# Index head weights of a sparse-attention layer: heads on partitions, then turned by four small transposes

## The chip, the core and the metric

The kernel runs on one core of one Trainium2 chip. The time is the device time of one execution in microseconds (us); less is better. The engines run side by side, each in the order of its own queue, and wait for each other on semaphores: TensorE (PE in the profile, PEld for its weight loads), VectorE (DVE), ScalarE (ACT), GpSimd (POOL), and SyncE (SP), which issues the DMAs.

## What is computed

Eight sequences of 512 tokens with 128 features pass through two blocks. The first is sparse attention with an indexer, followed by four dense experts; the second has eight experts of width 336. The part that the change touches is the indexer's head weights `wI`: four numbers for each token, which weigh the four index heads before the best 64 keys of each query are chosen.

```python
xn = rmsnorm(x, norm1_w)
qI = (xn @ idx_wq).reshape(B, S, HI, DI)        # HI = 4 index heads, DI = 64
kI = xn @ idx_wk
wI = xn @ idx_ww                                # idx_ww: 128 x 4
idx_logits = jnp.einsum('bthd,bsd->bths', qI, kI)
idx_scores = jnp.einsum('bth,bths->bts', wI, jax.nn.relu(idx_logits))
_, topi = jax.lax.top_k(idx_scores, 64)         # after the causal mask
...
h = gelu(einsum('btd,edh->beth', xn2, w1) + b1) # four experts, 512 wide
eo = einsum('beth,ehd->betd', h, w2) + b2
```

## The kernel before

**Tiling.** One batch is a sequence of 512 tokens, four tiles of 128. Every exact product is made of three matmuls: each operand is split into a high and a low part, and `product` (L1142) adds high x high, high x low and low x high in PSUM. `xt_hi` and `xt_lo` hold the normed input of a batch with features on partitions and its 512 tokens as columns.

**Order.** The program is written out by hand, one queue per engine. A body of batch b does its attention, then its 16 expert blocks (n = 0 to 15). In the attention it also ranks the keys of batch b+1, and in the expert blocks it makes the index projections of batch b+2. The lead-in does this for batches 0 and 1, with `x_front` on TensorE (L1473).

**The expert blocks.** `hidden(n)` (L1405) makes the hidden units of block n, three blocks ahead of `expert_sum(n)` (L1413). ScalarE applies the Gelu twice (L554), once into `h_hi` and once into `h_sb`; GpSimd subtracts for the low part `h_lo` (L397); `expert_sum(n)` waits for that. VectorE closes each expert of four blocks with `expert_out` (L812 to L822: two instructions, the first alone for expert 0). The close of the last expert frees a PSUM bank that the second step of the next batch's row maxima needs (`banks_free`, L1229).

**The index projections in the expert blocks.** The bank M1 first takes the transposed input (n = 9, L1172), which VectorE splits into `xt_hi` and `xt_lo`. At n = 11 TensorE makes the head weights with tokens on partitions: `index_rows` calls `token_rows`, which for each of the four token tiles takes 128 columns of `xt` as weights and the four columns of `idx_ww` as the moving operand, twelve matmuls of four columns, into M1[:, 0:16]. Right behind come project 0 into the bank V1 and project 1 into M1; project 1 waits until VectorE has copied the head weights out of M1 (`index_weights`, L748). Projects 2 and 3 stand at n = 13. ScalarE copies each projection (`parts`, L443) and VectorE puts it together (`assemble`, L741). ScalarE's copies of projects 0 and 1 stand in its queue after the Gelus of block 14, ahead of those of block 15; the copies of 2 and 3 stand after block 15. `nmT` is a buffer of four rows and 512 columns that the attention uses for row maxima (`shift_rows`, L481).

Of the kernel before, what the change touches and what calls it, by code (L numbers as in the profile page):

```python
# [19 lines left out]
F32, F32R, BF16 = mybir.dt.float32, mybir.dt.float32r, mybir.dt.bfloat16  # L20
# [4 lines left out]
P = 128  # L25
# [48 lines left out]
def build(nc, x, proj, small1, w1, w2, small2, gate, up, down, cident, cmask, clow, cexp, out):  # L74
    cmask, cexp = cmask.bitcast(BF16), cexp.bitcast(BF16)
    with ExitStack() as ctx:
# [5 lines left out]
        def sig(name, per=1):  # L82
            return Signal(ctx.enter_context(nc.semaphore(name)), per)
# [30 lines left out]

        var_ready, rstd_ready, xn_ready, xnT_ps, xnT_ready = (
            sig("var_ready"), sig("rstd_ready"), sig("xn_ready"), sig("xnT_ps"), sig("xnT_ready"))
        wi_ps, wi_ready, ki_ps, ka_ready, kb_ready = (
            sig("wi_ps"), sig("wi_ready"), sig("ki_ps"), sig("ka_ready"), sig("kb_ready"))
        NSPLIT = HI + 2 * G
# [311 lines left out]
        def _(act):  # L431
# [11 lines left out]
            def parts(b, n):  # L443
                src, hi = split_bank(n), kq_t[:, n % 4, :].bitcast(F32R)
                act.wait_ge(split_ps.sem, split_ps.at(b, n + 1))
                if n >= 4:
                    act.wait_ge(split_done.sem, split_done.at(b, n - 3))
                if HI <= n < HI + G:
                    ins = nc.scalar.activation(hi, src, ACT.Identity, bias=sm1[:, C_SPLIT + 3:C_SPLIT + 4])
                else:  # L450
                    ins = nc.scalar.copy(hi, src)
                ins.then_inc(split_hi.sem, 1)

            def index_keys(b):
                act.wait_ge(ki_ps.sem, ki_ps.at(b, 1))
                nc.scalar.copy(ka[:, :], V[:, 1, :]).then_inc(ka_ready.sem, 1)
# [61 lines left out]
            def body(b, tail, ahead, front):  # L518
                shift_rows(b, 0)
                if not ahead:  # L520
                    act.wait_ge(split_ps.sem, split_ps.at(b, NSPLIT))
                    nc.scalar.copy(ra_hi[:, :], sm2[:, 0:C_AB1]).then_inc(weights2_hi.sem, 1)
                if ahead:
                    relus(b + 1, 0)
                for g in range(G):
                    exponentials(b, g, ahead)
                    group_out(b, g)
                    if not ahead and g == 2:
                        front_route(0)
                    if ahead and g + 1 < NT:  # L530
                        relus(b + 1, g + 1, range(HI if g + 2 < NT else HI - 1))
                act.wait_ge(aoT_ps.sem, aoT_ps.at(b, 1))
                nc.scalar.copy(aoT[:, :], M0).then_inc(aoT_ready.sem, 1)
                if ahead:
                    parts(b + 1, HI)

                act.wait_ge(x2_ready.sem, x2_ready.at(b, 1))
                for i in range(NT):
                    last = nc.scalar.activation(sq[:, i, :], x2[:, i, :], ACT.Square, scale=D ** -0.5, accum_out=ms[:, i:i + 1])  # L539
                last.then_inc(ms_ready.sem, 1)  # L540
                if ahead:
                    parts(b + 1, HI + 1)
                    values_in(b + 1)
                    for n in range(HI + 2, NSPLIT - 1):
                        parts(b + 1, n)
                act.wait_ge(lg_ready.sem, lg_ready.at(b, 1))
                nc.scalar.activation(ge[:, :, :], ge[:, :, :], ACT.Exp).then_inc(ge_ready.sem, 1)

                for n in range(N1):
                    act.wait_ge(up_ps.sem, up_ps.at(b, n + 1))  # L550
                    if n >= HR:
                        act.wait_ge(down_done.sem, down_done.at(b, n - HR + 1))
                    for dst in (h_hi, h_sb):
                        last = nc.scalar.activation(dst[:, n % HR, :], S[:, n % LAG1, :], ACT.Gelu_apprx_tanh,  # L554
                                                    bias=sm1[:, C_B1 + n:C_B1 + n + 1])
                    last.then_inc(h_ready.sem, 1)
                    if ahead and n == 1:
                        parts(b + 1, NSPLIT - 1)
                    if n == WT_AT + LAG1:
                        act.wait_ge(wT_ps.sem, wT_ps.at(b, 1))  # L560
                        nc.scalar.copy(wT(b)[0:3 * E1], M0b[0:3 * E1, 0:T]).then_inc(wT_ready.sem, 1)
                    e = n - WT_AT - LAG1 - 1
                    if 0 <= e < E1:
                        act.wait_ge(se_ps.sem, se_ps.at(b, e + 1))
                        nc.scalar.copy(se_sb[:, e, :], M0).then_inc(se_ready.sem, 1)
                    if ahead and n == MASK_AT + LAG1:
                        masks_in(b + 1)
                    if not ahead and n == 3:
                        front_actor(0)
                    if not ahead and n == 8:  # L570
                        act.wait_ge(weights2_in[0].sem, 16)
                        act.wait_ge(weights2_in[1].sem, 16)
                    if not ahead and 8 <= n < 8 + len(thirds):
                        src, hi, _ = part2(*thirds[n - 8])
                        nc.scalar.copy(hi, src).then_inc(weights2_hi.sem, 1)
                    if not ahead and n == N1 - 1:
                        act.wait_ge(wT2_zero.sem, 1)
                        front_weights(0, 0)
                    if front and n == N1 - 2:
                        parts(b + 2, 0)  # L580
                        parts(b + 2, 1)
                if front:
                    parts(b + 2, 2)
                    parts(b + 2, 3)
                    index_keys(b + 2)

            for n in range(HI):
                parts(0, n)
            index_keys(0)
# [6 lines left out]
            values_in(0)  # L596
            for n in range(NSPLIT - 2, NSPLIT):
                parts(0, n)
            for n in range(HI):
                parts(1, n)  # L600
            index_keys(1)
# [539 lines left out]
        def _(pe):  # L1141
# [17 lines left out]
            def token_rows(dst, c, w):  # L1159
                for i in range(NT):  # L1160
                    t = slice(P * i, P * i + P)
                    last = product(dst[:, w * i:w * i + w], xt_hi[:, t], xt_lo[:, t], proj_hi[:, c:c + w], proj_lo[:, c:c + w])
                return last
# [9 lines left out]

            def index_rows(b):
                pe.wait_ge(xnT_ready.sem, xnT_ready.at(b, 1))
                token_rows(M1, WI, HI).then_inc(wi_ps.sem, 1)

            def index_project(b, n):
                if n == 1:
# [177 lines left out]
            def body(b, tail, ahead, front):  # L1357
# [81 lines left out]
                for n in range(N1):  # L1439
                    expert_sum(n)  # L1440
                    if n + LAG1 < N1:
                        hidden(n + LAG1)
                    if n == WT_AT:
                        pe.wait_ge(wp_ready.sem, wp_ready.at(b, 1))
                        for i in range(NT):
                            last = nc.tensor.transpose(M0b[0:3 * E1, P * i:P * i + P],
                                                       wp[:, i, :, :].rearrange("p k e -> p (k e)"), identb[:, :])
                        last.then_inc(wT_ps.sem, 1)
                    if 0 <= n - WT_AT - 1 < E1:
                        expert_spread(n - WT_AT - 1)  # L1450
                    if ahead and n == MASK_AT:
                        mask_transpose(b + 1)
                    if not ahead and n == 1:
                        pe.wait_ge(lg2_ready.sem, 1)
                        front_actor(0, 0)
                    if not ahead and n == 4:
                        front_actions(0)
                    if not ahead and n == 12:
                        front_weights(0)
                    if front:  # L1460
                        if n == 9:
                            norm_transpose(b + 2)
                        elif n == 11:
                            index_rows(b + 2)
                            index_project(b + 2, 0)
                            index_project(b + 2, 1)
                        elif n == 13:
                            index_project(b + 2, 2)
                            index_project(b + 2, 3)
# [3 lines left out]
            def x_front(b):  # L1473
                norm_transpose(b)
                index_rows(b)
                for n in range(HI):
                    index_project(b, n)
                index_keys(b)

# [186 lines left out]
```

## Time and profile before

| | us |
|---|---|
| median of 3 runs | 1572.02 |
| lowest and highest | 1570.76, 1572.73 |
| the profiled execution | 1566.88 |
| its span, first to last instruction | 1564.9 |

The profiled execution is one run of its own and lies 5.1 us under the median. Its TensorE clock was granted at 0.965 of full speed on the mean. Instructions are named by engine, line and tiles; the time that an instruction starts counts from the start of the span. In the timeline, a matmul's duration includes its passage through the array, so the next matmul starts before it ends; the chain of waits counts only the time that each adds.

### The profile page before, as it was taken

The page shows a single profiled execution, that of the slowest core. Times are in us where ns is not written, and L with a number is a line of the kernel's source. Part 1 is how long each engine was busy: PE and PEld are TensorE (multiplying, and loading weights), DVE is VectorE, ACT ScalarE, POOL GpSimd, SP SyncE. Part 2 cuts the span into 40 slices and gives each one's busy share as a digit, 9 for nine tenths or more (in the row PEclk, how much of TensorE's full clock was granted, in tenths as well). Part 3 has the DMA queues.
Part 4 walks back from the last instruction along what each step waited for, and adds up shares of the span by engine and source line. Part 5 has one row for each costly group of instructions (what it writes and reads, how often), then busy time and mean ns, then how long its engine had stood idle before and what let it go on. Part 6 is the DMA issues. An engine that isn't in the chain of part 4 may idle for free.

```text
span 1564.9 us, 21302 instructions
## 1 busy us (share of the span) xinstructions
PE 1363.6 (87%) x7281; PEld 920.4 (59%) x7360; DVE 1191.8 (76%) x2644; ACT 797.0 (51%) x1393; POOL 443.8 (28%) x355
## 2 busy tenths in 40 slices
PE   4378988998998999899899899888699999999997
PEld 3144664574475466466466556456477776767775
DVE  5878878878977987887887886636677877787785
ACT  3114654573574465465465456337355555555553
POOL 2000040050041032023005005005454554554554
PEclk9679999999999999999999999999799999999999
DMA  4000000000000000000000003000000000000000
GB/s 149 13 1 15 8 8 13 3 14 8 8 14 8 8 14 1 15 15 1 14 8 8 15 1 120 8 8 1 11 1 8 7 1 7 8 1 8 7 7 8
DMA packets 14955, 22.51 MB, mean 14 GB/s; under 512 B 7040, under 2 KB 7808, under 8 KB 14208
## 3 DMA queue, kind: packets, MB, share of 16 engines
q1 hardware_dynamic: 14848, 21.16, 4.5%
q8 instruction: 58, 0.95, 0.3%
q14 instruction: 49, 0.40, 0.1%
HBM read 10.39 MB, written 2.10 MB: 8 GB/s over the span
## 4 chain that ended last, share of the span: by engine, by line
PE 42%; DVE 35%; issue 7%; ACT 6%; DMA 4%; POOL 3%; SPq 2%; DVEq 0%; POOLq 0%; ACTq 0%
DVE nm L800 6%; DVE sc_sb L783 4%; PE S L1143 4%; DVE m L781 4%; PE S L1145 4%; PE S L1144 4%; PE S L1248 4%; PE S L1247 4%; DVE gu_sb L1097 3%; DVE sc_sb L769 3%; PE V L1143 3%; PE S L1280 3%; DVE hs_sb L1105 3%; PE S L1281 2%; POOL h_lo L397 2%
## 5 line engine op out<-in xcount | busy, mean ns | idle before, releaser
L420 POOL TENSOR_TENSOR h_lo<-hs_sb,h_hi 128x512 fp32r<-128x512 f32 x168 | 221.5, 1319 | 212.8 <-ACT h_hi L636 211.6
L493 ACT ACTIVATE scratch<-S 128x1024 f32<-128x1024 f32 (+3 forms) x256 | 174.5, 702 | 195.2 <-PE S L1281 192.3
L800 DVE TENSOR_REDUCE nm<-S 128x2 f32<-128x256 f32 (+3 forms) x256 | 201.4, 820 | 53.1 <-PE S L1248 50.9
L397 POOL TENSOR_TENSOR h_lo<-scratch,h_hi 128x512 fp32r<-128x512 f32 x128 | 165.9, 1308 | 133.1 <-ACT scratch L554 132.2
L1248 PE MATMUL S<-k_g,q_m 128*128 128x384 f32 (+3 forms) x512 | 185.9, 448 | 8.8 <-DVE nm L800 8.7
L1097 DVE TENSOR_TENSOR gu_sb<-sg_sb,S 128x512 f32<-128x512 f32 x168 | 114.8, 683 | 97.3 <-PE S L1145 59.7
L1247 PE MATMUL S<-bad,nbig 128*128 128x128 bf16 (+3 forms) x488 | 148.6, 318 | 41.7 <-DVE nm L800 19.8
L1281 PE MATMUL S<-q_m,k_g 128*128 128x256 f32 (+3 forms) x512 | 180.2, 430 | 0.0
L389 POOL TENSOR_TENSOR ve<-ms,rms_eps 128x4 f32<-128x4 f32 x8 | 1.6, 198 | 558.1 <-ACT aoT L539 558.1
L628 ACT ACTIVATE sg_sb<-S 128x512 f32<-128x512 f32 x168 | 100.3, 597 | 114.9 <-PE S L1145 114.1
L1280 PE MATMUL S<-badT,nbig 128*128 128x256 bf16 (+3 forms) x496 | 144.0, 306 | 12.8 <-DVE nm L800 7.4
L636 ACT CAST h_hi<-hs_sb 128x512 fp32r<-128x512 f32 x168 | 103.5, 616 | 99.1 <-DVE hs_sb L1105 98.9
L781 DVE MAX8 m<-sc_sb 128x8 f32<-128x128 f32 (+3 forms) x256 | 126.5, 494 | 8.3
L1247 PEld LDWEIGHTS S<-bad,nbig 128*128 128x128 bf16 x512 | 50.8, 99 | 126.0 <-DVE nm L800 44.5
L783 DVE MATCH_REPLACE8 sc_sb<-m,sc_sb 128x128 f32<-128x128 f32 (+3 forms) x256 | 121.8, 476 | 0.0
L1280 PEld LDWEIGHTS S<-badT,nbig 128*128 128x128 bf16 x512 | 49.1, 96 | 120.9 <-issue 59.7
L1105 DVE TENSOR_TENSOR hs_sb<-gu_sb,M 128x512 f32<-128x512 f32 x168 | 115.5, 687 | 5.8
L554 ACT ACTIVATE h_hi<-S,sm 128x512 fp32r<-128x512 f32 x128 | 89.9, 703 | 46.2 <-PE S L1145 44.9
L1248 PEld LDWEIGHTS S<-k_g,q_m 128*128 128x128 f32 x512 | 106.8, 211 | 0.1
L1281 PEld LDWEIGHTS S<-q_m,k_g 128*128 128x128 f32 x512 | 100.8, 200 | 0.3
L1291 PE MATMUL V<-scratch,v_aug 128*32 128x512 f32 (+3 forms) x1024 | 92.4, 445 | 0.0
L554 ACT ACTIVATE scratch<-S,sm 128x512 f32<-128x512 f32 x128 | 89.3, 698 | 0.0
(252 smaller groups left out, 3154.4 us busy)
## 6 DMA issues: line engine op xcount, KB each, us to landing
q_m<-q_g SPq DMA_DIRECT2D x128, 64.0 KB, 2.0
x_all<-in_x SPq DMA_DIRECT2D x8, 256.0 KB, 2.7
scratch<-in_w SPq DMA_DIRECT2D x2, 1024.0 KB, 5.9
q_m<-nmT SPq DMA_DIRECT2D x128, 2.0 KB, 1.7
out<-yout SPq DMA_DIRECT2D x8, 256.0 KB, 2.0
stage<-in_gate SPq DMA_DIRECT2D x1, 1344.0 KB, 5.9
stage<-in_up SPq DMA_DIRECT2D x1, 1344.0 KB, 8.7
stage<-in_down SPq DMA_DIRECT2D x1, 1344.0 KB, 12.6
```

What stands on the lines that cost most here:

```text
L397: nc.gpsimd.tensor_tensor(h_lo[:, n % HR, :], h_sb[:, n % HR, :], h_hi[:, n % HR, :].bitcast(F32), ALU.subtract).then_inc(lo_ready.sem, 1)
L420: nc.gpsimd.tensor_tensor(h2_lo[:, r, :], hs_sb[:, r, :], h2_hi[:, r, :].bitcast(F32), ALU.subtract).then_inc(lo2_ready.sem, 1)
L493: nc.scalar.activation(probs[:, e % 4, :, 0:w], S[:, 2 * p:2 * p + 2, 0:w], ACT.Exp, scale=SCALE)\
L554: last = nc.scalar.activation(dst[:, n % HR, :], S[:, n % LAG1, :], ACT.Gelu_apprx_tanh, bias=sm1[:, C_B1 + n:C_B1 + n + 1])
L781: st.add(nc.vector.max(m8[:, :], sc))
L783: st.add(nc.vector.match_replace(sc, m8[:, :], sc, MARK))
L800: nc.vector.tensor_reduce(nm[:, g, i, 2 * p:2 * p + 2], S[:, 2 * p:2 * p + 2, 0:n_i], AX.X, ALU.max, negate=True).then_inc(max_done.sem, 1)
L1105: nc.vector.tensor_tensor(hs_sb[:, slot(n, par), :], gu_sb[:, n % 2, :], M[:, spread_of(n) % 2, :], ALU.mult)\
L1247: nc.tensor.matmul(S[:, r, 0:n_i], nbig[:, :], bad[:, b % 2, i, 0:n_i], start=True, stop=False)
L1248: last = nc.tensor.matmul(S[:, r, 0:n_i], q_m[:, g % 2, r, P * i:P * i + P], k_g[:, g, 0:n_i], start=False, stop=True)
L1280: nc.tensor.matmul(S[:, r, 0:w], nbig[:, :], badT[:, j, P * j:T], start=True, stop=False)
L1281: last = nc.tensor.matmul(S[:, r, 0:w], k_g[:, g, P * j:P * j + P], q_m[:, g % 2, r, P * j:T], start=False, stop=True)
```

## The change

TensorE now makes the head weights with the heads on partitions: one product, with the four columns of `idx_ww` as weights and all 512 tokens as the moving operand, into M1[0:4, :]. ScalarE copies these four rows into `nmT`, bitcast to plain float32. TensorE turns them with four transposes of 4x128 into M1[:, 0:16], where VectorE finds them as before. Two semaphores are added, `wiT_ps` from TensorE to ScalarE and `wiT_ready` back.

In the expert blocks the product stands where the twelve matmuls stood, with project 0 behind it. The transposes stand at n = 12, after `expert_sum(12)` and `hidden(15)`, and project 1, which followed project 0, now stands after them. ScalarE's new copy stands ahead of its copies of projects 0 and 1, after the Gelus of block 14. In the lead-in the transposes stand between projects 0 and 1, and ScalarE's copy ahead of the batch's first projection.

```diff
--- before.py
+++ after.py
@@ -114,6 +114,7 @@
 
         var_ready, rstd_ready, xn_ready, xnT_ps, xnT_ready = (
             sig("var_ready"), sig("rstd_ready"), sig("xn_ready"), sig("xnT_ps"), sig("xnT_ready"))
+        wiT_ps, wiT_ready = sig("wiT_ps"), sig("wiT_ready")
         wi_ps, wi_ready, ki_ps, ka_ready, kb_ready = (
             sig("wi_ps"), sig("wi_ready"), sig("ki_ps"), sig("ka_ready"), sig("kb_ready"))
         NSPLIT = HI + 2 * G
@@ -451,6 +452,10 @@
                     ins = nc.scalar.copy(hi, src)
                 ins.then_inc(split_hi.sem, 1)
 
+            def index_rows(b):
+                act.wait_ge(wiT_ps.sem, wiT_ps.at(b, 1))
+                nc.scalar.copy(nmT[0:HI, :].bitcast(F32), M1[0:HI, :]).then_inc(wiT_ready.sem, 1)
+
             def index_keys(b):
                 act.wait_ge(ki_ps.sem, ki_ps.at(b, 1))
                 nc.scalar.copy(ka[:, :], V[:, 1, :]).then_inc(ka_ready.sem, 1)
@@ -577,6 +582,7 @@
                         act.wait_ge(wT2_zero.sem, 1)
                         front_weights(0, 0)
                     if front and n == N1 - 2:
+                        index_rows(b + 2)
                         parts(b + 2, 0)
                         parts(b + 2, 1)
                 if front:
@@ -584,6 +590,7 @@
                     parts(b + 2, 3)
                     index_keys(b + 2)
 
+            index_rows(0)
             for n in range(HI):
                 parts(0, n)
             index_keys(0)
@@ -596,6 +603,7 @@
             values_in(0)
             for n in range(NSPLIT - 2, NSPLIT):
                 parts(0, n)
+            index_rows(1)
             for n in range(HI):
                 parts(1, n)
             index_keys(1)
@@ -1173,7 +1181,14 @@
 
             def index_rows(b):
                 pe.wait_ge(xnT_ready.sem, xnT_ready.at(b, 1))
-                token_rows(M1, WI, HI).then_inc(wi_ps.sem, 1)
+                product(M1[0:HI, :], proj_hi[:, WI:WI + HI], proj_lo[:, WI:WI + HI], xt_hi[:, :], xt_lo[:, :])\
+                  .then_inc(wiT_ps.sem, 1)
+
+            def index_columns(b):
+                pe.wait_ge(wiT_ready.sem, wiT_ready.at(b, 1))
+                for i in range(NT):
+                    last = nc.tensor.transpose(M1[:, HI * i:HI * i + HI], nmT[0:HI, P * i:P * i + P].bitcast(F32), ident[0:HI, 0:HI])
+                last.then_inc(wi_ps.sem, 1)
 
             def index_project(b, n):
                 if n == 1:
@@ -1463,6 +1478,8 @@
                         elif n == 11:
                             index_rows(b + 2)
                             index_project(b + 2, 0)
+                        elif n == 12:
+                            index_columns(b + 2)
                             index_project(b + 2, 1)
                         elif n == 13:
                             index_project(b + 2, 2)
@@ -1473,7 +1490,9 @@
             def x_front(b):
                 norm_transpose(b)
                 index_rows(b)
-                for n in range(HI):
+                index_project(b, 0)
+                index_columns(b)
+                for n in range(1, HI):
                     index_project(b, n)
                 index_keys(b)
```

## Rows read from the trace of the kernel before

**Rows 1.** The page, part 1: busy us, share of the span, instructions of an engine

```profile
PE 1363.6 (87%) x7281; PEld 920.4 (59%) x7360; DVE 1191.8 (76%) x2644; ACT 797.0 (51%) x1393; POOL 443.8 (28%) x355
```

**Rows 2.** Busy time by stretch: us, PE, PEld, DVE, ACT, POOL (instructions), granted clock, DMA, GB/s

```profile
343.40:351.70 8.30, 8.30 (x43) 6.71 (x42) 4.99 (x8) 5.26 (x9) 3.84 (x3) 1.00 0.01 2
```

**Rows 3.** The chain of waits, 340 to 354 us: start, us, what

```profile
340.54 0.44 PE M L1153 x4
...
345.00 0.11 PE M L1145
...
348.01 0.23 PE S L1143
...
350.81 0.43 PE S L1143
...
351.74 0.76 DVE scratch L815
...
352.52 0.70 DVE scratch L820
```

**Rows 4.** Timeline of ScalarE and GpSimd (start, us, engine, line, instruction, [idle before])

```profile
344.50 0.68 ACT L554 ACTIVATE scratch<-S,sm 128x512 f32<-128x512 f32 x1
345.96 0.59 ACT L451 CAST kq_t<-V 128x512 fp32r<-128x512 f32 x1 [0.78 <-PE V L1145]
346.65 0.59 ACT L451 CAST kq_t<-M 128x512 fp32r<-128x512 f32 x1
348.05 0.69 ACT L554 ACTIVATE h_hi<-S,sm 128x512 fp32r<-128x512 f32 x1 [0.81 <-PE S L1145]
348.64 0.68 ACT L554 ACTIVATE scratch<-S,sm 128x512 f32<-128x512 f32 x1
...
349.39 1.29 POOL L397 TENSOR_TENSOR h_lo<-scratch,h_hi 128x512 fp32r<-128x512 f32 x1 [2.85 <-ACT scratch L554]
```

**Rows 5.** Timeline, 343.7 to 345.6 us: the products and VectorE's copy of the weights

```profile
343.72 0.17 PE L1143 MATMUL M<-proj_hi,xt_hi 128*128 128x4 f32 x1
...
344.86 0.25 PE L1145 MATMUL M<-proj_hi,xt_lo 128*128 128x4 f32 x1
...
345.22 0.17 DVE L750 COPY wi_sb<-M 128x16 f32<-128x16 f32 x1 [1.21 <-PE M L1145]
```

**Rows 6.** Timeline: four full transposes and who reads them; a copy ahead of a Gelu

```profile
331.07 0.58 ACT L565 COPY scratch<-M 128x512 f32<-128x512 f32 x1
331.55 0.70 ACT L554 ACTIVATE h_hi<-S,sm 128x512 fp32r<-128x512 f32 x1
...
340.38 0.60 PE L1153 MATMUL M<-ident,xn 128*128 128x128 f32 x4
...
341.08 0.75 DVE L732 TENSOR_SCALAR xt_hi<-M,sm 128x512 fp32r<-128x512 f32 x1 [5.34 <-PE M L1153]
```

**Rows 7.** ScalarE's groups by line: line, engine, operation, count, busy us, mean ns

```profile
L483 ACT CAST nmT<-M 4x512 fp32r<-4x512 f32 x32 | 18.0, 561 | 86.6 <-PE M L1273 86.6
```

**Rows 8.** Timeline of ScalarE in the lead-in of batch 0

```profile
30.87 1.90 ACT L435 CAST w_hi<-scratch 128x2048 fp32r<-128x2048 f32 x1 [2.42 <-DMA scratch<-in_w]
```

**Rows 9.** Busy time by stretch: the index projections of batch 1

```profile
85.70:91.40 5.70, 5.49 (x18) 4.38 (x18) 3.63 (x9) 0.70 (x2) 0.00 (x0) 0.50 0.01 1
```

**Rows 10.** Busy time by stretch: three falls of the granted clock

```profile
257.00:260.40 3.40, 3.40 (x14) 2.11 (x12) 2.18 (x3) 0.00 (x0) 0.00 (x0) 0.51 0.00 0
362.90:366.20 3.30, 3.30 (x15) 2.00 (x14) 1.77 (x3) 0.57 (x1) 0.00 (x0) 0.51 0.00 0
489.00:492.40 3.40, 3.40 (x14) 1.93 (x12) 1.97 (x3) 0.57 (x1) 0.00 (x0) 0.50 0.01 1
```

**Rows 11.** Busy time by stretch: three periods, from weight copy to weight copy

```profile
218.20:345.20 127.00, 113.88 (x676) 73.25 (x682) 102.60 (x235) 67.67 (x123) 24.29 (x20) 0.99 0.04 9
...
471.00:597.00 126.00, 113.85 (x676) 73.22 (x682) 102.46 (x235) 67.67 (x123) 24.29 (x20) 0.99 0.04 9
597.00:721.40 124.40, 112.28 (x676) 72.30 (x682) 102.41 (x235) 67.64 (x123) 24.32 (x20) 1.00 0.04 10
```

## The prediction, made before the change was run

> **What bounds the kernel now.** I read the page's busy shares first: TensorE 87% and VectorE 76% of the span [rows 1]. That is an average over stages, so I went next to the stage that holds the edit. It comes eight times, once a batch: twice in the lead-in (batches 0 and 1) and six times inside the expert stage of the batch two before (batches 2 to 7). I take the second of the six as the pattern. The busy-time table [rows 2] shows TensorE busy without a gap from 343.4 to 351.7, ScalarE for 5.26 of these 8.30 us and VectorE for 4.99. The chain of waits [rows 3] is the view to trust: it runs over TensorE's 512-column matmuls at 0.23 us each, takes in the twelve four-column products at 0.11 us, and meets its first wait only at 350.81 (the 0.43 us piece). Then it leaves TensorE for the two VectorE instructions that close the last expert (351.74, 352.52), and these free the bank for the next batch's row maxima.
>
> The reader should look hard at that 0.43 us piece. The last product of the experts, expert_sum(15), waits there for GpSimd's h_lo at 349.39, which waits for ScalarE's two Gelus of block 15 at 348.05 and 348.64 [rows 4]. So TensorE is full, but the end of the stage hangs on when ScalarE starts the Gelu of block 15. Before the change this Gelu waits for hidden(15) on TensorE. The copies of projects 0 and 1, which stand ahead of it in ScalarE's queue, are over by then: the second starts at 346.65 [rows 4].
>
> **What goes and what comes on TensorE.** Twelve products with four columns go: the first starts at 343.72 and the last at 344.86 [rows 5], and in the chain each takes 0.11 us [rows 3], 1.33 us for the twelve. (VectorE sits idle for 1.21 us ahead of its copy of their result at 345.22 [rows 5], and for the same time in the other five periods, so one of them stands for all.) In their place stand three matmuls with 512 columns at 0.233 us, 0.70 us, and four small transposes. No row shows a transpose out of four partitions into four columns. The nearest are the four full transposes of xn, 0.44 us for four in the chain, at 340.54 [rows 3]. The other neighbour is a 512-column matmul at 0.233, 0.93 us for four. I take 0.44, as the weights have the same 128 columns; half of it, 0.22, and 0.93 are the ends. TensorE thus has 1.33 - 0.70 - 0.44 = 0.19 us a batch less to do.
>
> **What moves.** Project 1 (three matmuls, 0.70 us) leaves its place behind project 0 and comes after expert_sum(12), hidden(15) and the four transposes. It waits for VectorE's copy of the turned weights, since that copy frees its bank; before, the copy was done by the time that project 0 was. Behind the waiting TensorE instruction stand expert_sum(13), projects 2 and 3, expert_sum(14) and (15) and the index keys.
>
> **Added on ScalarE.** One copy of 4x512 out of PSUM, 0.56 us by the shift copy of the same shape [rows 7]. The second Gelu of block 14 starts at 344.50 [rows 4] and lets the next in 0.58 us later (as 348.05 to 348.64), so the copy runs from 345.08 to 345.64. TensorE wants it at 346.68 (below): 1.0 us of cover, made of project 0, expert_sum(12) and hidden(15). ScalarE sat idle for 0.78 us in that place [rows 4]. I cost it at nothing; if the cover were gone, up to 0.56 us a batch would come on top.
>
> **The sum, step by step,** for this period.
> - hidden(15) left TensorE at 348.01, where expert_sum(13) begins in the chain [rows 3]. After the change this point lies 1.33 - 0.70 us earlier for the products, and 0.70 us earlier again because project 1 no longer stands ahead: 346.68.
> - Four transposes: 347.12.
> - VectorE's copy starts 0.10 us after the transposes leave TensorE (340.38 + 0.60 to 341.08 [rows 6]) and takes 0.17 us [rows 5]: over at 347.39. TensorE waits some 0.3 us here; it did not before.
> - From a release to the end of a product of three: h_lo ended at 349.39 + 1.29 = 350.68 [rows 4], and expert_sum(15), which it released, was followed by VectorE at 351.74 [rows 3], 0.04 us behind its end: 1.02 us. So project 1 is complete at 348.41.
> - ScalarE's copy of project 1 starts at 348.45, and the Gelu of block 15, next in the queue, 0.48 us later (331.07 to 331.55, a copy followed by a Gelu [rows 6]): 348.93. Before, 348.05. That is **+0.88 us**.
> - The h_lo of block 15, expert_sum(15) and the closing VectorE pair follow by the same 0.88 us. A second way to the same end comes out alike: VectorE assembles project 1, project 3 waits for that, ScalarE copies it, VectorE assembles it, and the last expert follows at some 352.6 in place of 351.74.
>
> The low end: with transposes that cost nothing and no wait at all, project 1 still follows hidden(15). 346.68 + 0.70 + 0.16 for the tail of its last matmul + 0.04 + 0.48 is 348.06, the old 348.05. So this path has no gain in it, and the low end is 0. With transposes at 0.93 us and a full 0.59 us of copy ahead of the Gelu it is 0.88 + 0.49 + 0.11 = 1.5 us, the high end. I stay at 0.88, with 0.6 to 1.1 as likely, because every other term has a row of its own.
>
> What is late next: the row maxima of the next batch wait for the last expert, and VectorE works through them in order; from there the chain goes on through VectorE and TensorE without a transfer from outside. I let the whole 0.88 us through, six times: 5.3 us.
>
> **The lead-in.** In batch 0, ScalarE waits 2.42 us for a weight transfer before the first Relu can start [rows 8]; what the edit does there is hidden, up to that much. In batch 1 the granted clock is 0.50 [rows 9], so I double the terms: 2.66 us of products go, 1.40 and 0.88 come, with 0.3 for VectorE's copy and 0.1 for the restart. Project 1, which stays directly behind, comes 0.0 to 0.2 us later. I take 0.2.
>
> **Total.** +5.5 us: from 1566.88 (the profiled execution, 1564.9 of it span) to 1572.4. The median of the runs before, 1572.02, lies 5.1 above the profiled one, and I leave that distance as it is: **1577.5**.
>
> **Rivals.** (a) TensorE is the bound and its saved slots come through. For it: TensorE without a gap in [rows 2] and the chain's twelve pieces [rows 3]. By rows, 6 x 0.19 in the expert stages and some 0.4 in the lead-in make 1.5 us: 1570.5, faster than before. It decides if the Gelu of block 15 starts by 348.05, that is if ScalarE's copy of project 1 doesn't hold it up; the order of ScalarE's queue speaks against. Chance 0.12. The Trainium skill, Perfetto Trace Analysis, section Identifying the Most-Contended Engine, says to improve the engine with the highest occupancy first, and to judge TensorE by its weight loads; these too are the fullest row of the stretch (6.71 of 8.30 us in [rows 2]), so by that rule the edit gains.
>
> (b) TensorE's clock. The granted clock falls to about 0.5, the 1.2 GHz level, for some 3.4 us at 257, 362.9 and 489 us [rows 10], each time in the row maxima that follow the expert stage, where TensorE has gaps. Periods of 127.0 and 126.0 us hold such a fall, and the one of 124.4 has none [rows 11]: 1.6 to 2.6 us each. The edit adds gaps just ahead and shifts the work, so their number can change either way. Three falls more: 1577.5 + 4.8 = 1582.3, chance 0.12. Three fewer: 1572.7, chance 0.14.
>
> **Chances.** The forecast 0.62, with 0.6 to 1.1 us a batch: 1575.8 to 1578.8. A measurement can tell about 0.2%, 3.1 us, from no change. Slower: 0.59 of the forecast and 0.12 of more falls, 0.71. Same: 0.03 of the forecast, 0.11 of fewer falls and 0.08 of (a), 0.22. Faster: 0.07, where (a) or fewer falls go further. The range leaves out (a) and the outer parts of (b): 1571.5 to 1582.0.
>
> **What would show it.** Right: in the profile after, the Gelu of block 15 follows ScalarE's copy of project 1 at once, with the idle time ahead of the copy and not of the Gelu; TensorE idles some 0.3 us for VectorE's weight copy; from the first matmul of the index weights to VectorE's closing pair 0.9 us more pass in each of the six; periods without a fall of the clock are 125.3 in place of 124.4 us. Wrong: the pair closes as early as before, the four transposes take far from 0.44 us, or the periods differ by falls of the clock alone.

## The result, and the profile after

| us | median | lowest, highest | runs |
|---|---|---|---|
| before, same chip | 1570.76 | 1569.28, 1572.73 | 5 |
| after | 1580.39 | 1578.77, 1586.03 | 5 |

The ratio of the two is 1.0068, with a 95% interval of 1.005 to 1.0087: the changed kernel is slower, by 9.6 us on the medians. The forecast was 1577.5 us, 5.5 us more than before, with a range of 1571.5 to 1582.0. The sign and the range held; the loss is nearly twice the one that was worked out.

From here on t is the time since TensorE's first matmul of the index weights in a stage. In the pattern stage of before it is 343.72 [rows 5], so the Gelu of block 15 starts at t = 4.33 [rows 4] and VectorE closes the last expert at t = 8.02 [rows 3]. The profiled execution of after took 1586.03 us, 1584.0 of it span. I show the fifth of its six expert stages, in which t = 0 is 729.03; the marks that the text uses lie within 0.02 us of these in all six.

The page of after, part 1 (busy us, share of the span, instructions):

```profile
PE 1373.4 (87%) x7241; PEld 918.7 (58%) x7320; DVE 1197.2 (76%) x2644; ACT 799.7 (50%) x1401; POOL 444.3 (28%) x355
```

Against [rows 1] the shares tell nothing: no engine moved by more than a point. The busy time by stretch of after (columns as in [rows 2]) does more. The first line is the stage, the second a whole period without a fall of the clock:

```profile
728.90:737.20 8.30, 7.81 (x35) 5.16 (x33) 4.12 (x6) 5.21 (x10) 3.88 (x3) 1.00 0.01 3
...
729.03:855.07 126.04, 112.88 (x672) 71.40 (x677) 103.18 (x236) 67.86 (x125) 24.31 (x20) 1.00 0.04 10
```

In as long a stretch of the stage TensorE's weight loads fell from 6.71 us [rows 2] to 5.16, and TensorE is no longer full. The period grew from 124.4 us [rows 11] to 126.04.

The chain of waits of after through the same stage (start, us, what; "issue" is time in which the engine waited for nothing that the profile shows):

```profile
731.75 0.24 PE S L1153
731.99 0.35 PE M L1190 x4
...
732.43 0.19 DVE wi_sb L758
...
732.66 0.50 PE M L1151
...
733.66 0.60 ACT kq_t L452
...
734.28 0.03 DVE qi L753
734.32 0.63 issue
734.95 0.76 DVE scratch L823
...
735.73 1.62 DVE scratch L828
...
737.37 0.04 DVE qi L753
737.41 0.63 issue
738.03 0.74 DVE qi L753
738.77 0.67 DVE scratch L823
...
739.47 0.70 DVE scratch L828
740.22 0.23 PE S L1262
```

In before the chain stayed on TensorE until the last expert was complete [rows 3]. Now it leaves at 733.66 with ScalarE's copy of project 1, and from 734.28 on it never leaves VectorE: assembly of project 1, the two instructions that close expert 2 (L823, L828), assembly of projects 2 and 3, the close of the last expert. The Gelu of block 15 is not on it. And one piece is out of size: L828, an add, with 1.62 us.

The timeline of after for the same stage (as [rows 4, 5]):

```profile
730.39 0.56 ACT L457 COPY nmT<-M 4x512 f32<-4x512 f32 x1
...
732.43 0.18 DVE L758 COPY wi_sb<-M 128x16 f32<-128x16 f32 x1 [3.12 <-PE M L1190]
...
732.66 0.50 PE L1151 MATMUL M<-xt_hi,proj_hi 128*128 128x512 f32 x1 [0.34 <-DVE wi_sb L758]
...
733.66 0.59 ACT L452 CAST kq_t<-M 128x512 fp32r<-128x512 f32 x1 [2.23 <-PE M L1153]
...
734.14 0.69 ACT L559 ACTIVATE h_hi<-S,sm 128x512 fp32r<-128x512 f32 x1
...
735.49 1.29 POOL L398 TENSOR_TENSOR h_lo<-scratch,h_hi 128x512 fp32r<-128x512 f32 x1 [3.62 <-ACT scratch L559]
...
735.73 1.61 DVE L828 TENSOR_TENSOR scratch<-scratch 128x512 f32<-128x512 f32 x1
...
738.69 0.74 DVE L823 SCALAR_TENSOR_TENSOR scratch<-S,sm,scratch 128x512 f32<-128x512 f32 x1
```

The Gelu of block 15 starts at t = 5.11, directly behind ScalarE's copy of project 1, which holds the idle time (2.23 us) in its place, as foretold: 0.78 us later than before. But the closing instruction starts at t = 9.66, 1.64 us later, and no wait stands behind its line: it was held by VectorE's own queue. (TensorE's last product of the experts starts at 737.41 and takes 0.40 us, so it was complete at t = 8.78.) The add at 735.73 starts 0.24 us after GpSimd's h_lo of block 15 did, and ends 0.56 us after h_lo's end (735.49 + 1.29 = 736.78; 735.73 + 1.61 = 737.34).

What this add takes elsewhere, and what other short VectorE instructions do beside an h_lo, the trace of **before** shows. Its timeline, first around a pair of h_lo at 318.35, then the same add of expert 2 in the stage that begins at 719.96:

```profile
318.22 0.17 DVE L708 TENSOR_TENSOR ge<-ge,wp 128x16 f32<-128x16 f32 x1
318.35 2.55 POOL L397 TENSOR_TENSOR h_lo<-scratch,h_hi 128x512 fp32r<-128x512 f32 x2 [8.08 <-ACT scratch L554]
318.43 1.25 DVE L703 CAST wp<-ge 128x16 bf16<-128x16 f32 x1
319.71 1.22 DVE L708 TENSOR_TENSOR ge<-ge,wp 128x16 f32<-128x16 f32 x1
320.97 0.17 DVE L703 CAST wp<-ge 128x16 bf16<-128x16 f32 x1
...
724.96 0.69 DVE L820 TENSOR_TENSOR scratch<-scratch 128x512 f32<-128x512 f32 x1
```

A VectorE instruction on 16 columns takes 0.17 us, and 1.22 to 1.25 us if it starts while one h_lo runs: each ends about when one of the two h_lo does. The add of expert 2 takes 0.69 us in before, since there it is all but over (t = 5.69) when h_lo of block 15 starts (t = 5.67). This row stood in the trace when I predicted, and I didn't read it.

**Theory after the result.** Two ways lead to the close of the last expert. One goes through ScalarE: Gelu of block 15, h_lo, last product. The other goes through VectorE's queue, in which expert 2's close now stands behind the late assembly of project 1, falls into h_lo and takes 0.92 us longer. The loss is 1.64 us six times, 9.8 us. **Rivals:** the late Gelu alone sets the end and the add is a bystander; or the four transposes and their waits cost it, not the new order; or the loss is falls of TensorE's clock.

### The profile page after: what moved, and what is told of

It reads as the page before. It is cut to its first block, busy times and chain, and to the rows that moved or that the text cites. A ratio compares the mean times of both kernels' runs of the same rounds, so it can differ in the third digit from the quotient of the medians.

```text
span 1584.0 us, 21230 instructions
## 1 busy us (share of the span) xinstructions
PE 1373.4 (87%) x7241; PEld 918.7 (58%) x7320; DVE 1197.2 (76%) x2644; ACT 799.7 (50%) x1401; POOL 444.3 (28%) x355
## 4 chain that ended last, share of the span: by engine, by line
PE 46%; DVE 31%; issue 7%; ACT 6%; DMA 4%; POOL 3%; SPq 2%; DVEq 0%; POOLq 0%; ACTq 0%
DVE nm L808 6%; PE S L1151 5%; PE S L1153 5%; PE S L1152 5%; DVE sc_sb L791 4%; PE S L1263 4%; DVE m L789 4%; PE S L1262 4%; PE V L1151 3%; PE S L1295 3%; DVE sc_sb L777 3%; PE V L1153 3%; PE V L1152 2%; PE S L1296 2%; DMA q_m<-q_g 2%
## 6 DMA issues: line engine op xcount, KB each, us to landing
stage<-in_down SPq DMA_DIRECT2D x1, 1344.0 KB, 11.6
```

## The experiments

Runs of the kernel before stood beside each group on the same chip: a median of 1569.48 us for experiments 1, 2, 3 and 5, 1569.65 for 4, 6 and 7, and 1570.16 for 8.

**1. VectorE's close of expert 2 taken out of the way.** The changed kernel, with this on VectorE:

```diff
                 if front:
+                    expert_out(b, 2)
                     index_weights(b + 2)
 ...
-                expert_out(b, 2)
+                if not front:
+                    expert_out(b, 2)
```

> The changed kernel with one VectorE edit: expert_out(2), the close of the third expert, stands ahead of the index weight copy instead of behind assemble(1). Measured by the time from the first matmul of the index weights to VectorE's closing instruction of the last expert (8.03 us before the change, 9.74 after). Theory (the change costs 0.8 us by the Gelu of block 15 behind ScalarE's copy of project 1, and 0.9 us more because the add of expert_out(2) now falls into GpSimd's h_lo of block 15 and takes 1.61 us in place of 0.69): the add is back at 0.69 us, the closing instruction waits for TensorE alone, 8.8 us; the time lies some 5.5 us under the changed kernel and some 5 us over the one before. Rival (the rest beyond 0.8 us is falls of TensorE's clock, the long add costs nothing): 9.7 us, and the time of the changed kernel.

Measured: 1580.38 us, 1.0068 of before (1.0053 to 1.0084). Its timeline, with t = 0 at 728.04:

```profile
728.19 3.00 POOL L398 TENSOR_TENSOR h_lo<-scratch,h_hi 128x512 fp32r<-128x512 f32 x2 [0.59 <-ACT scratch L559]
...
728.37 0.75 DVE L823 SCALAR_TENSOR_TENSOR scratch<-V,sm,scratch 128x512 f32<-128x512 f32 x1
...
729.15 0.89 DVE L828 TENSOR_TENSOR scratch<-scratch 128x512 f32<-128x512 f32 x1
...
733.15 0.70 ACT L559 ACTIVATE h_hi<-S,sm 128x512 fp32r<-128x512 f32 x1
...
736.85 0.75 DVE L823 SCALAR_TENSOR_TENSOR scratch<-S,sm,scratch 128x512 f32<-128x512 f32 x1 [0.39 <-PE S L1155]
```

The stage does what was expected (the 9.74 named there for the changed kernel is 9.66 in its trace): the close comes at t = 8.81, and now waits 0.39 us for TensorE. The Gelu is as late as in the changed kernel (t = 5.11). So the late Gelu by itself costs 0.79 us, and the other 0.85 us came through VectorE's queue. The time missed: 5.5 us under the changed kernel were expected, and it is level with it, as the rival had it; experiment 7 is about that.

**2. ScalarE's copy of project 1 put behind the Gelus.** The changed kernel, with this on ScalarE:

```diff
                         parts(b + 2, 0)
-                        parts(b + 2, 1)
                 if front:
+                    parts(b + 2, 1)
                     parts(b + 2, 2)
```

> The changed kernel with one ScalarE edit: its copy of project 1 stands behind the Gelus of block 15, no longer ahead of them. Theory: the Gelu starts when hidden(15) is done, some 3.0 us after the first matmul of the index weights in place of 5.1, and GpSimd's h_lo is over before VectorE's add of expert_out(2), which takes 0.69 us again. The closing instruction then waits for VectorE's assemble(3), 8.8 us, since project 1 is still late; 5.5 us under the changed kernel. Rival (the Gelu's place is the whole cost): back to 8.0 us and to the time of the kernel before.

Measured: 1578.1 us, 1.0065 (1.0045 to 1.0085). Its timeline, t = 0 at 723.43:

```profile
726.43 0.69 ACT L559 ACTIVATE h_hi<-S,sm 128x512 fp32r<-128x512 f32 x1 [0.61 <-PE S L1153]
...
730.12 0.69 DVE L828 TENSOR_TENSOR scratch<-scratch 128x512 f32<-128x512 f32 x1
...
732.17 0.75 DVE L823 SCALAR_TENSOR_TENSOR scratch<-S,sm,scratch 128x512 f32<-128x512 f32 x1
```

The Gelu starts at t = 3.00, 1.33 us earlier than in the kernel before, and h_lo is long over when the add of expert 2 comes. The add stands where it stood in the changed kernel (t = 6.69 and 6.70), only h_lo has moved, and it takes 0.69 us in place of 1.61: so it was h_lo that held it. Still the close comes at t = 8.74, with no wait behind it. This is the way through VectorE's queue alone: 8.74. With 0.92 us more for the add it gives 9.66, what the changed kernel shows. The first rival, the late Gelu as the only cause, falls. The time, 1.0065 of before against 1.0068 of the changed kernel, missed the 5.5 us that were expected to come back.

**3. The new order without the transposes.** The kernel before, twelve products kept, with project 1 moved as in the change:

```diff
                             index_project(b + 2, 0)
+                        elif n == 12:
                             index_project(b + 2, 1)
```

> The kernel before, twelve four-column products and no transposes, with one TensorE edit: project 1 stands behind expert_sum(12) and hidden(15). Theory (the place of project 1 does it, by ScalarE's queue and by the long add on VectorE): the Gelu of block 15 comes 0.6 us later than before, the add of expert_out(2) falls into GpSimd's h_lo and takes some 1.6 us, 9.5 us to the closing instruction against 8.03; 8 to 9 us over the kernel before. Rival (the transposes, the added copy and the wait for VectorE's weight copy do it): 8.0 to 8.2 us, no more than 1 us over the kernel before.

Measured: 1580.69 us, 1.0062 (1.0039 to 1.0085). Its timeline, t = 0 at 726.34:

```profile
731.16 0.69 ACT L554 ACTIVATE h_hi<-S,sm 128x512 fp32r<-128x512 f32 x1
...
732.51 1.29 POOL L397 TENSOR_TENSOR h_lo<-scratch,h_hi 128x512 fp32r<-128x512 f32 x1 [3.34 <-ACT scratch L554]
...
732.74 1.61 DVE L820 TENSOR_TENSOR scratch<-scratch 128x512 f32<-128x512 f32 x1
```

Moving three matmuls of project 1 behind hidden(15) is enough to make the Gelu 0.49 us late (t = 4.82), to bring the add into h_lo (1.61 us again), and to close at t = 9.37, 1.35 us later than before: most of the 1.64. The time, 9.7 us over before by the ratio, is near the 8 to 9 expected.

**4. The transposes without the new order.** The changed kernel, with the turn and project 1 back at n = 11:

```diff
                             index_project(b + 2, 0)
-                        elif n == 12:
                             index_columns(b + 2)
                             index_project(b + 2, 1)
```

> The changed kernel with the transposes and project 1 back at n = 11, right behind project 0: the turned form without the move of project 1. Theory: TensorE now waits for ScalarE's copy (some 0.5 us) and for VectorE's (0.3 us); hidden(15) and with it the Gelu of block 15 come some 0.8 us later than in the kernel before, but project 1 no longer stands between; VectorE's add of expert_out(2) ends about when GpSimd's h_lo starts, 0.7 us; the closing instruction at 8.8 us, some 4.5 us over the kernel before. Rival (only the place of project 1 costs): 8.0 us, as before.

Measured: 1580.58 us, 1.0062 (1.0041 to 1.0083). Its timeline, t = 0 at 724.90:

```profile
726.86 0.41 PE L1190 MATMUL M<-ident,nmT 4*128 4x4 f32 x4 [0.40 <-ACT nmT L457]
...
729.99 0.69 ACT L559 ACTIVATE h_hi<-S,sm 128x512 fp32r<-128x512 f32 x1 [0.81 <-PE S L1153]
...
730.66 0.69 DVE L828 TENSOR_TENSOR scratch<-scratch 128x512 f32<-128x512 f32 x1
731.34 1.29 POOL L398 TENSOR_TENSOR h_lo<-scratch,h_hi 128x512 fp32r<-128x512 f32 x1 [3.63 <-ACT scratch L559]
733.68 0.75 DVE L823 SCALAR_TENSOR_TENSOR scratch<-S,sm,scratch 128x512 f32<-128x512 f32 x1 [0.19 <-PE S L1153]
```

Here TensorE waits 0.40 us for ScalarE's copy, a wait that the change had covered, and 0.34 us for VectorE's. The Gelu is as late as in the changed kernel (t = 5.09). But the add of expert 2 is over when h_lo starts, and the close comes at t = 8.78. So the transposes, with the waits around them, cost 0.76 us in this place without any contention; the new order without them costs 1.35 (experiment 3). Neither part is free, and the two don't add up to the 1.64 of the change, as they lengthen the same two ways. From the Gelu to the close it is 3.70 us in experiment 1, 3.69 in experiment 4 and 3.69 in before.

**5. The early close on the kernel before.** The edit of experiment 1, made to the kernel before.

> The kernel before with the VectorE edit alone: expert_out(2) ahead of the index weight copy. Theory: in the kernel before the add ends just as GpSimd's h_lo of block 15 begins and nothing waits for it, so 8.0 us to the closing instruction as before and no change of the time within 2 us. Rival (the early close is a gain of its own, whatever the change does): up to 0.7 us a batch less, 4 us under the kernel before.

Measured: 1575.54 us, 1.0032 (1.0014 to 1.005). The expected 8.0 missed, as the close comes at t = 8.30 to 8.33, and so did the time, 5.0 us over before by the ratio where no change within 2 us was expected. Its timeline, t = 0 at 720.77:

```profile
721.87 0.86 DVE L820 TENSOR_TENSOR scratch<-scratch 128x512 f32<-128x512 f32 x1
722.77 0.17 DVE L750 COPY wi_sb<-M 128x16 f32<-128x16 f32 x1
```

In before, VectorE sat idle for 1.21 us ahead of its copy of the weights [rows 5]; the early close fills this and more, so the copy starts at t = 2.00 in place of 1.50, and TensorE's project 1, which waits for it, at 2.22 in place of 2.04. Its first matmul then takes 0.34 us to the start of the next in place of 0.23, and the Gelu of block 15 comes 0.28 us later (t = 4.61). The place has room only with the change, where 3.12 us are idle there.

**6. All three orders at once.** The changed kernel with the edits of experiments 1 and 2, and with the turn ahead of hidden(15):

```diff
                     expert_sum(n)
+                    if front and n == 12:
+                        index_columns(b + 2)
                     if n + LAG1 < N1:
                         hidden(n + LAG1)
 ...
                         elif n == 12:
-                            index_columns(b + 2)
                             index_project(b + 2, 1)
```

> The changed kernel with three edits: the four transposes stand ahead of hidden(15), so that hidden(15) hides VectorE's weight copy; ScalarE's copy of project 1 stands behind the Gelus of block 15; expert_out(2) stands ahead of the index weight copy. Theory: all that the change costs in the stage is order, so 8.1 to 8.3 us from the first matmul of the index weights to VectorE's closing instruction (8.02 before, 9.66 after the change), the long add gone; the time within 2 us of the kernel before where falls of TensorE's clock are alike. Rival (the turned form costs by itself, by the copy and the transposes): 8.8 us or more.

Measured: 1579.47 us, 1.0056 (1.0037 to 1.0075). The close comes at t = 8.51, later than expected, and the time is 8.8 us over before by the ratio, not within 2. For the close the timeline has the reason (t = 0 at 722.61):

```profile
728.72 0.50 PE L1153 MATMUL M<-xt_hi,proj_hi 128*128 128x512 f32 x1 [0.51 <-DVE qi L753]
```

Project 3 waits for VectorE's assembly of project 1, which the edit of experiment 2 made late. The two edits don't add up.

**7. The kernels again, unchanged.** Before and after ran once more as they are, since experiments 1 to 6 gave times above their stage sums: by their ratios 10.7, 10.2, 9.7, 9.7, 5.0 and 8.8 us over before, where six times the delay of the close makes 4.7, 4.3, 8.1, 4.6, 1.8 and 2.9.

> The kernel before, unchanged, as a kernel of its own. Both theories: 8.02 us in the stage and a ratio of 1.000 with its interval; it shows how far two sets of runs of one kernel differ, and a second profile of it, how the falls of TensorE's clock differ from run to run.

> The changed kernel, unchanged, a second time. Theory (1.64 us in each of six stages, and nothing else that belongs to the change): 9.66 us in the stage, 9.8 us over the kernel before on the mean, with the falls of TensorE's clock at other places than in the first profile. Rival (falls of the clock that the change causes are a lasting part): falls at the same places, and more than 12 us over the kernel before.

Measured: 1570.18 us (0.9998, 0.9984 to 1.0013) and 1582.31 us (1.0073, 1.0053 to 1.0094). The difference stands, and its size, 12.1 us on the medians, is that of the rival (more than 12). But the falls of TensorE's clock are not all at the same places in two profiles of the same kernel: in the third of the five whole periods of the table's stretch after has 6.8 us at the lower clock and after again none. The next table takes the stretch from the first index stage of the six to the attention's sum in batch 6, which holds all six; the time at the lower clock (1.2 GHz) is summed from the granted clock of the trace. The shortest of the periods in it, from one index stage to the next, is in each profile one without a fall.

| profile | length of the stretch | of it at the lower clock | close, t | shortest period |
|---|---|---|---|---|
| before | 715.7 | 10.2 | 8.02 | 124.43 |
| before again | 715.3 | 10.2 | 8.02 | 124.42 |
| after | 727.4 | 13.7 | 9.66 | 126.03 |
| after again | 728.0 | 17.1 | 9.66 | 126.03 |
| exp. 1, early close | 725.8 | 23.9 | 8.81 | 125.22 |
| exp. 2, Gelu first | 722.4 | 13.7 | 8.74 | 125.11 |
| exp. 3, order alone | 725.3 | 13.7 | 9.37 | 125.76 |
| exp. 4, in place | 724.1 | 20.5 | 8.78 | 125.20 |
| exp. 5, before, early close | 719.0 | 13.7 | 8.32 | 124.75 |
| exp. 6, three orders | 721.5 | 17.1 | 8.51 | 124.90 |

The last two columns go together: where no fall comes between, each period is longer than that of before by what the close is later, within 0.05 us (experiment 1: 0.79 and 0.79; after: 1.60 and 1.64). So in every variant the stage's delay passes on in full.

At half the clock, work that TensorE sets takes twice the time, and a fall costs about half of its length: in the two profiles of before, the 10.2 us lengthened the periods that hold them by 5.5 and 4.8 us. For after: 6 x 1.64 = 9.8 us, and (13.7 - 10.2) / 2 = 1.8 us, together 11.6 of the 11.7 that the stretch grew. For experiment 1: 6 x 0.79 = 4.7 and (23.9 - 10.2) / 2 = 6.9 make 11.6, against 10.1; the same sum lies within 1.5 us of the other rows. So in this profile the early close gained what it should and lost it to some seven falls of 3.4 us in place of three.

The granted clock of every run says the same of the times. On the mean it is 0.962 in the runs of before and 0.961 in both sets of the changed kernel, so falls make no more than some 2 us of the 10 to 12 by which that kernel is slower (an estimate: half of the added time at the lower clock). It is 0.958 to 0.959 in experiments 1, 4, 5 and 6, which makes 4 to 6 us in the same way. In experiments 2 and 3 it is 0.960 to 0.961, and that leaves some 4 us of experiment 2's time open.

**8. The same with the falls filled in.** To take them away I gave TensorE products that nobody reads where it idles in the row maxima, in the kernel before, the changed kernel, that of experiment 1, and a new one with the turn ahead of hidden(15) and the early close, but ScalarE's copy of project 1 left ahead of the Gelus:

```diff
             def max_scores(b, g):
+                if g >= 2:
+                    keep_busy(V[:, 0, :], 4)
 ...
                         last.then_inc(max_ps.sem, 1)
+                        if (g, i) in ((0, 2), (0, 3), (1, 0), (1, 1)):
+                            keep_busy(V[:, 0, :], 1)
```

> The kernel before, with products whose results nobody reads put on TensorE where it waits in the stage of the row maxima: four of 128x512 ahead of the row maxima of groups 2 and 3 (where it waits up to 2.6 us for the transfer of q_m in the traces so far), and one behind four of the pairs of groups 0 and 1. They are there to hold the clock up, so that the expert stages can be compared without its falls. If falls follow these waits (theory 1): fewer than the 20 us at the lower clock of the kernel before, and a time of 1565 to 1570 us, faster than before. If falls come regardless (theory 2): as many as before, and the fillers only stand in the way: 1571 to 1576 us. Stage: the closing VectorE instruction of the last expert stays at 8.0 us after the first index product.

> The changed kernel with the same fillers. The closing VectorE instruction stays at 9.66 us, 1.64 us later than in the kernel before, in six batches: 9.8 us. If the stage is the whole loss (theory 1): 9.8 us over the kernel before with fillers, within 2 us. If part of the loss were falls of the clock that the change brings about (theory 2): the difference to the filled kernel before is well below the measured 9.6 to 12 us of the unfilled pair and below 8 us.

> The changed kernel with VectorE's share of expert 2 ahead of its copy of the turned weights, and the fillers. Stage: closing at 8.8 us, 0.8 later than before, in six batches 4.7 us. If the falls of the clock ate what this order gave back (theory 1): 4.7 us over the kernel before with fillers and 5 us under the changed kernel with fillers. If its stage gain is given back elsewhere in the batch (theory 2): level with the changed kernel with fillers, within 1.5 us.

> The changed kernel with three orders changed, and the fillers: the four turns ahead of the first product of hidden block 15 instead of behind it, VectorE's share of expert 2 ahead of its copy of the weights, and ScalarE's copy of project 1 left ahead of the Gelus of block 15. Stage: closing at 8.2 to 8.5 us (between the 8.02 of before and the 8.8 of the early close alone), so 1 to 3 us over the kernel before with fillers. If the turns ahead of the hidden product make TensorE wait for ScalarE's copy (the rival): closing at 8.8 us or later, as with the early close alone or worse.

Busy time by stretch of the filled kernel before and then of the filled changed kernel, over the stretch of the table:

```profile
218.40:933.70 715.30, 661.32 (x4017) 423.37 (x4015) 586.38 (x1342) 378.17 (x684) 126.37 (x104) 1.00 0.04 9
```

```profile
217.30:946.60 729.30, 667.78 (x3986) 420.00 (x3985) 591.35 (x1341) 379.07 (x690) 126.56 (x104) 1.00 0.04 9
```

| with fillers | time | ratio to before | the stretch | at the lower clock | waits for q_m | close, t |
|---|---|---|---|---|---|---|
| before | 1570.49 | 1.0000 (0.9989 to 1.001) | 715.3 | 0 | 0.2 | 8.01 |
| after | 1584.21 | 1.0092 (1.0076 to 1.0108) | 729.3 | 6.8 | 1.5 | 9.65 |
| early close | 1577.87 | 1.0055 (1.0039 to 1.0071) | 721.2 | 0 | 1.3 | 8.81 |
| turn early | 1576.94 | 1.0042 (1.0029 to 1.0055) | 719.3 | 0 | 1.7 | 8.41 |

The falls in the stretch are gone in three of four kernels, so these idle times have a part in them; why two of 3.4 us stayed in the filled changed kernel is not shown. The filled kernel before gained nothing by it: a period without a fall became 125.2 us in place of 124.4, and the 0.8 us a period ate what the falls gave back. My 1565 to 1570 for it missed, at the edge.

The differences to the filled kernel before now add up from the profile. Early close: 6 x 0.80 = 4.8, and 1.1 us more of waiting for the transfer of q_m, 5.9 in all; the stretch grew by 5.9. Turn early: 6 x 0.40 + 1.5 = 3.9, against 4.0. After: 6 x 1.64 = 9.8, half of 6.8 and 1.3 make 14.5, against 14.0. On the clock the early close is 6.3 us under the changed kernel (1577.87, 1584.21), so the gain of experiment 1 is real and the falls had hidden it.

The differences in whole time (13.7, 7.4 and 6.5 us) miss the numbers put down beforehand (9.8 within 2, 4.7, and 1 to 3): those counted the stage alone, not the waits for q_m, nor what lies behind the stretch, where the falls differ too. Why the falls and the waits for q_m are fewer in the kernel before than in its variants was not settled. No version here beats the kernel before; of those with the turned weights the last one has the lowest median, though its interval (1.0029 to 1.0055) overlaps that of the filled early close.

## Why the prediction came out as it did

- **TensorE's part** held, with the transposes at the lower side: four of them take 0.35 us in the chain of after, between 0.22 and 0.93, where I took 0.44. TensorE came to them at t = 2.96, just as worked out, and idled 0.34 us for VectorE's copy (I said 0.3).
- **ScalarE's copy** is hidden: it starts at t = 1.36, the foretold place, takes 0.56 us, and is wanted at 2.96. Experiment 4 shows the price without that cover: TensorE waits 0.40 us.
- **The Gelu of block 15** came 0.78 us later; forecast 0.88, and 0.09 of the difference is the transposes.
- **The step that failed** is "A second way to the same end comes out alike". Its size was nearly met where the add of expert 2 is undisturbed: that way then ends at t = 8.74 (experiment 2), and the forecast's 352.6 is t = 8.9. No rows stand beside that 352.6, so the agreement can't be told from luck. For I listed only the assemblies of VectorE's queue on it. Between those of projects 1 and 2 stands the close of expert 2. Its first instruction moved from t = 4.22 to 5.92, and its add from before h_lo of block 15 into it: 0.92 us more, on the path. The term of 0.88 us a batch should have been 1.64, the six 9.8 in place of 5.3.
- **The range** held by luck in part. 1580.39 lies above the 1575.8 to 1578.8 of the forecast proper; the range reached up to 1582.0 for more falls of the clock, and what filled it was VectorE's add.
- **The whole amount passes through** to the next batch: right. Periods without a fall went from 124.44 to 126.04 us, 1.60 of the 1.64. The 125.3 that the prediction named for them is what experiment 1 has (125.22), where the Gelu alone is late.
- **The lead-in** can't be told from the noise: the first index stage of the six begins at 216.72 in before and 216.88 in after, but at 218.2 in before's second profile.
- **Rival (a)**, TensorE's saved slots, fell: its weight loads dropped by 1.55 us in the stretch of [rows 2], and the stage grew. By the rule of the Trainium skill cited with it the fullest row is the one to improve; here the row that set the end was VectorE, the emptier one in that stretch.
- **Rival (b)**, falls of the clock, is a part: 1.8 us of the 11.7 in the stretch of the profiled pair. (The whole spans of that pair differ by 19.1 us; most of the rest lies behind the stretch, where after spent 17.0 us more at the lower clock. Its profiled run was the slowest of its five.) Its mark, periods that differ by falls alone, is not met.

What h_lo does to the add is a rule that I could have looked up. The Trainium skill, SBUF — State Buffer, section Who interferes with whom, says that a VectorE instruction with two inputs in SBUF contends with a GpSimd instruction that reads SBUF, that their contention is an exclusive lock, and that issue order decides which of the two blocks. The trace agrees: the add, the later one, ends 0.56 us after h_lo, a little under its own length. So does the converse: in experiment 1 the early add is caught between two h_lo, takes 0.89 us, and the pair of h_lo takes 3.00 in place of 2.69 us.

## What to carry to other kernels

When an edit moves a step, follow the queue of every engine that the step passes and write down all that stands between two of its parts there, not the step's own instructions alone. For each of these that moves, look at what it will then run beside: an add that ended as GpSimd's subtraction began took 0.92 us more once it came 1.7 us later. And where a variant's time doesn't follow its stage, compare periods without a fall of the clock, and sum the time at the lower clock over the same stretch, before the theory is given up.

## What the runs showed of the hardware

- Some VectorE instructions that have all their data in SBUF are held when they start while a GpSimd subtraction of 128x512 runs: 1.25 and 1.22 us for 16 columns (0.17 alone), which end with it, and 1.61 for the add of 512 (0.69 alone), which ends 0.56 us behind it. The instruction that closes an expert, with one operand in PSUM, is not held: 0.75 us at 728.37 in experiment 1, inside the pair of h_lo. Nor are the two that rank the keys, though they read and write SBUF alone. In before they take the same inside three h_lo as elsewhere:

```profile
197.28 3.76 POOL L397 TENSOR_TENSOR h_lo<-scratch,h_hi 128x512 fp32r<-128x512 f32 x3
...
197.49 0.69 DVE L781 MAX8 m<-sc_sb 128x8 f32<-128x512 f32 x1
...
199.81 0.68 DVE L783 MATCH_REPLACE8 sc_sb<-m,sc_sb 128x512 f32<-128x512 f32 x1
```

- Four transposes out of four partitions into four columns take 0.35 us in the chain, 0.09 each, against 0.11 for one full transpose [rows 3].
- 0.23 us products in TensorE's idle times kept the clock at 1.00 over 715 us of the filled kernel before; without them it spent 10.2 us of as long a stretch at the lower level (1.2 GHz). In the filled changed kernel 6.8 us at the lower level stayed.
